# A second sum buffer, the last image summed on TensorE, and the merged taps made on ScalarE

## The chip, the cores and the metric

The kernel runs on all eight cores of one Trainium2 chip. Every core does nearly the same work on all eight images (its own first) and hands back its own image. The metric is the device time of the slowest core in microseconds: before the change the median of three runs is 557.61 us (553.27, 557.61 and 562.0).

## The reference, cut to what matters

Input is `x` of 8 images, 16 by 16 tokens, 192 channels, fp32. Four layers follow, each with a residual. The change lies in the third:

```
x = x + L0_conv(gn(x))            # Haar bands, gates, 1x1
x = x + L1_conv(gn(x))            # attention with relative positions, 12 heads, 256 tokens
t = tokens(x)
t = t + L2_attn(ln(t))            # this layer
t = t + L2_ffn(ln(t))             # quantised MLP, 192 -> 768 -> 192
t = t + L3_attn(ln(t)); t = t + L3_ffn(ln(t))     # own image only

# L2_attn, query q (tokens x 192), 12 heads of 16 channels, 9 taps
dw   = depthwise conv over tokens, 9 taps, of q
key  = grouped pointwise (16 x 16 per head) of dw + pw_b
w    = softmax over 9 taps of (key * q) @ ak_w + ak_b
v    = q @ pt_w + pt_b
out  = sum over 9 taps of w[head, tap] * v[token + tap - 4]

# L2_ffn needs, before its first matmul, over all tokens: the absolute maximum of
# ln(t) for each channel (for its scales), so it starts when the last image is done.
```

## The kernel before, in words

The five compute queues (PE, ACT, DVE, POOL, and SP for transfers) each run one instruction list, written out by hand. Attention of all eight images runs as 96 heads in a software pipeline of steps `i` from -12 to 110; `hooks` hangs other work on a step (lines 350 to 359 hold the step numbers), and after the last step `follow` (line 394) goes through the one list `SLIDING` (line 363), of which each engine takes the entries it has a function for, in the list's order. So an entry's place in the list sets what waits behind it on every engine that has a part in it. Hooks of one step run in the order in which they are given.

For image `b` of layer 2, in halves of 128 tokens (`half = 2b, 2b+1`):
- `norm` (DVE, L2239), `turn` (PE, L1229) and `copy_norm` (ACT, L1707) make the transposed query `qpad`.
- Images 0 to 4 have six of the nine taps multiplied by ACT (L1718) and added by POOL (L872 to L879), and `pointwise` on PE (L1246, L1247). Images 5 to 7 use `part` (`convolve`, L1263), 18 matmuls an image with weights in which tap and pointwise are merged. These weights, `merged_all`, are made by `merge_taps` at step 90 on DVE (L2257), 18 instructions.
- `gate` (DVE, L2247) multiplies by the query. `turn_norm(5)` on PE, step 101, waits for the gate of image 3 (`sp_ca`).
- `kernels` (PE, L1275), `maxima` (DVE, L2265, L2266), `exponents` (ACT, L1726) and `weights` (DVE, L2275 to L2277) make the tap weights of two images at a time.
- `values` (PE L1286, ACT L1734) stores the values to memory; `load_windows` on SP (L708) loads, for each half, nine shifted copies (864 KB) into one of four window buffers, and waits until that buffer's last half was summed.
- `slide` (`weigh_values`, DVE, L2304) multiplies a window by the weights. The nine products are then summed: the first half of images 0 to 2 by DVE (L2312) into the one buffer `osum`, which POOL adds to the residual (L898); the first half of images 3 to 7 by PE with identity matmuls (`sum_window`, L1298, L1299), copied back by ACT (`copy_sum`, L1740); the second half of every image by POOL (`second`, L893 to L905).
- `finish` (DVE L2322 to L2328, POOL L916, L917), `final_norm` (ACT, L1764), `final` (PE L1334, ACT L1771) and `extremes` (DVE, L2334) are the norm of the next layer and its channel maxima. `quantise` on PE (`turn_weights`, L1311 to L1317) and ACT (`copy_weights`, L1778, L1781) turns the FFN's second weights; DVE then reads their maxima (L2352).

The wait around the buffer `osum` is, in `weigh_values`:

```
if st == 0:
    dve.wait_ge(sp_used, half + 1)
    dve.wait_ge(sp_added, adds(b - 1) + 3)
```

The second line waits for POOL's L898 of the image before.

## Time and profile before

| | before |
|---|---|
| median of 3 runs | 557.61 us |
| profiled execution, its own time | 555.0 us |
| its span (slowest core, core 2) | 553.4 us (the eight: 546.1 to 553.4) |
| PE busy | 420.9 us (76%) |
| DVE busy | 378.3 us (68%) |
| ACT busy | 238.9 us (43%) |
| POOL busy | 166.3 us (30%) |
| granted TensorE clock, mean | 0.830 of 2.4 GHz |
| the chain that ended last | PE 45%, DVE 27%, SP's queue 8%, issue 6%, ACT 5%, POOL 5%, DMA 3% |

Times are microseconds from the start of the span on core 2. The heads of attention end at about 290 us, layer 2 at about 404 us, and the FFN's maxima begin the next layer there. The change lies in 283 to 404 us. A busy share is an average over stages that different engines bound, so the chain of waits and the timelines of this stretch are what to read. "issue" in the chain is time for which the profile shows no awaited instruction.

### The profile page before, as it was taken

How to read it: one execution, taken by the hardware profiler on the slowest of the kernel's cores; microseconds unless marked ns; L12 is line 12 of the kernel's file. 1: busy time of each engine (PE TensorE's matmuls, PEld its weight loads, DVE VectorE, ACT ScalarE, POOL GpSimd, SP SyncE). 2: the span in 40 equal slices, each digit the busy share in tenths (PEclk: the TensorE clock that was granted, in tenths of full speed). 3: DMA queues.
4: the chain of work that ended last, by engine and by line, in shares of the span. 5: the costliest groups of instructions: out<-in, count | busy, mean ns of one | idle time of the engine just before them, and what ended most of it. 6: DMA issues, size and time to landing. Idle time of an engine off the chain costs nothing.

```text
span 553.4 us, 7438 instructions; the slowest of 8 cores (546.1 to 553.4 us)
## 1 busy us (share of the span) xinstructions
PE 420.9 (76%) x2509; PEld 306.3 (55%) x2509; DVE 378.3 (68%) x856; ACT 238.9 (43%) x491; POOL 166.3 (30%) x197
## 2 busy tenths in 40 slices
PE   3379899989796698899976699953718461865997
PEld 3243447369574566666854587952614151443896
DVE  5899637555786377877576589788376898864432
ACT  4354522152164358867853012122338760653331
POOL 4200114230106000555237826869400163000100
PEclk9657778788789799999998699978756866768799
DMA  5300005745676744330045534442000026500000
GB/s 139 95 1 1 0 0 172 237 136 163 218 229 174 161 122 125 96 96 2 17 165 199 157 147 153 145 182 74 1 0 0 1 62 168 170 1 0 2 2 14
DMA packets 36145, 52.96 MB, mean 96 GB/s; under 512 B 6374, under 2 KB 32060, under 8 KB 35084
## 3 DMA queue, kind: packets, MB, share of 16 engines
q1 hardware_dynamic: 34108, 48.95, 29.7%
q10 hardware_dynamic: 2000, 3.54, 2.1%
q8 instruction: 20, 0.33, 0.2%
q14 instruction: 17, 0.14, 0.1%
HBM read 37.42 MB, written 12.44 MB: 90 GB/s over the span
## 4 chain that ended last, share of the span: by engine, by line
PE 45%; DVE 27%; SPq 8%; issue 6%; ACT 5%; POOL 5%; DMA 3%; ACTq 0%; DVEq 0%; POOLq 0%
PE ps L1188 6%; PE ps L1203 4%; PE ps L1512 3%; SPq L598 3%; PE ps L1263 3%; PE ps L1502 3%; PE ps L1246 3%; DVE arena L2427 2%; DVE nmx L1940 2%; PE ps L1029 2%; PE ps L1298 2%; SPq L586 2%; PE ps L1128 2%; DVE arena L2445 2%; PE ps L999 2%
## 5 line engine op out<-in xcount | busy, mean ns | idle before, releaser
L1940 DVE TENSOR_REDUCE nmx<-ps 128x2 f32<-128x512 f32 x96 | 63.2, 679 | 32.9 <-PE ps L968 32.5
L1536 ACT ACTIVATE arena<-ps 128x512 f32<-128x512 f32 x96 | 55.9, 588 | 50.7 <-PE ps L986 50.1
L968 PE MATMUL ps<-k_slot,q_slot 112*128 112x256 f32 x192 | 46.3, 332 | 9.9 <-DMA q_slot<-scr_relw_low 7.2
L986 PE MATMUL ps<-q_slot,k_slot 114*128 114x256 f32 x192 | 44.4, 317 | 2.0 <-DMA q_slot<-nmx_rows 1.1
L968 PEld LDWEIGHTS ps<-k_slot,q_slot 112*128 112x128 f32 x192 | 33.0, 211 | 18.9 <-DMA q_slot<-scr_relw_low 7.4
L1188 PE MATMUL ps<-arena,wqkv 96*96 96x512 f32 x64 | 37.1, 740 | 2.1 <-ACT arena L1608 2.1
L872 POOL TENSOR_TENSOR arena<-arena 96x256 f32<-96x256 f32 x30 | 22.7, 788 | 52.2 <-ACT arena L1718 52.2
L986 PEld LDWEIGHTS ps<-q_slot,k_slot 114*128 114x128 f32 x192 | 31.5, 202 | 7.7 <-ACT arena L1536 5.2
L2304 DVE TENSOR_TENSOR arena<-arena 128x1728 f32<-128x1728 f32 x16 | 31.2, 1969 | 0.0
L1718 ACT ACTIVATE arena<-arena,dw_sb 96x256 f32<-96x256 f32 x60 | 26.6, 497 | 0.1
L999 PE MATMUL ps<-arena 128*17 128x256 f32 x384 | 26.3, 393 | 0.0
L2583 DVE SCALAR_TENSOR_TENSOR res<-ps,arena,res 128x192 f32<-128x192 f32 x32 | 11.9, 413 | 20.2 <-PE ps L1512 20.2
L1298 PE MATMUL ps<-arena,ident 128*128 128x192 f32 x90 | 20.7, 399 | 6.2 <-DVE arena L2304 6.2
L1203 PE MATMUL ps<-arena,rel_bd 96*96 96x128 f32 x128 | 23.0, 353 | 2.5 <-DVE arena L2193 2.5
L1263 PE MATMUL ps<-arena 96*96 96x256 f32 x108 | 24.3, 378 | 0.0
L797 POOL TENSOR_TENSOR gsm<-gsm,negh 96x8 f32<-96x8 f32 x4 | 7.0, 1742 | 57.5 <-DVE gsm L2049 57.5
L1188 PEld LDWEIGHTS ps<-arena,wqkv 96*96 96x96 f32 x64 | 12.2, 200 | 21.1 <-issue 20.5
L1203 PEld LDWEIGHTS ps<-arena,rel_bd 96*96 96x96 f32 x128 | 20.6, 195 | 6.0 <-issue 4.2
L1298 PEld LDWEIGHTS ps<-arena,ident 128*128 128x128 f32 x90 | 19.5, 243 | 6.7 <-DVE arena L2304 6.7
L1263 PEld LDWEIGHTS ps<-arena 96*96 96x96 f32 x108 | 17.4, 162 | 5.2
L893 POOL TENSOR_TENSOR arena<-arena 128x768 f32<-128x768 f32 x8 | 16.1, 2012 | 13.4 <-DVE arena L2304 13.2
L1512 PE MATMUL ps<-arena 128*128 128x192 f32 x96 | 19.3, 337 | 0.8 <-DVE res L2583 0.6
(345 smaller groups left out, 1035.8 us busy)
## 6 DMA issues: line engine op xcount, KB each, us to landing
arena<-v_rows SPq DMA_DIRECT2D x16, 864.0 KB, 5.2
q_slot<-scr_q_top SPq DMA_DIRECT2D x12, 192.0 KB, 4.0
k_slot<-scr_k_top SPq DMA_DIRECT2D x12, 192.0 KB, 3.3
arena<-in_L_ffn_w_dram SPq DMA_DIRECT2D x1, 2304.0 KB, 11.1
q_slot<-arena SPq DMA_DIRECT2D x18, 96.0 KB, 2.8
res<-in_x_dram SPq DMA_DIRECT2D x4, 384.0 KB, 6.1
v_rows<-arena SPq DMA_DIRECT2D x8, 192.0 KB, 2.0
arena<-in_L_ffn_w_dram SPq DMA_DIRECT2D x1, 1536.0 KB, 8.9
```

Source lines behind the costliest of these rows:

```text
L968: last = nc.tensor.matmul(ps[:, SCORE_BANKS[j % 3], st * S:(st + 1) * S], q[0:-2, st * P:(st + 1) * P], k[0:-2, :], start=True, stop=True)
L986: last = nc.tensor.matmul(ps[:, 2 + i % 2, tt * S:(tt + 1) * S], k[:, tt * P:(tt + 1) * P], q[:, :], start=True, stop=True)
L999: last = nc.tensor.matmul(ps[32 * n:32 * n + V1_WIDE, 4, 0:S], values(i // NH, tt, i % NH), probs[:, i % 8, tt * S:(tt + 1) * S], start=tt ...
L1188: last = nc.tensor.matmul(ps[0:CH, bank, :], wqkv[0:CH, k, at:at + CH], xn[0:CH, k, n * BLK:(n + 1) * BLK], start=k == 0, stop=k == KC - 1)
L1203: last = nc.tensor.matmul(o, rel_bd[:, int(what == "rw"), i:i + IMG, :].rearrange("p k n -> p (k n)"), rhs, start=True, stop=True)
L1263: last = nc.tensor.matmul(ps[0:CH, CONV_BANK[b], kc * S:(kc + 1) * S], merged_all[:, kc, k, :], qpad[0:CH, kc, b, k:k + S], start=k == 0, ...
L1298: nc.tensor.matmul(bank, ident[:, :], windows[2 * b % 4][:, k, :], start=k == 0, stop=False)
L1512: last = nc.tensor.matmul(ps[:, 4 + e % 2, t * C:(t + 1) * C], m_hb[:, m % 4, t * P:(t + 1) * P], m_w2[:, m, :], start=m == ch[0], stop=m ...
L1536: nc.scalar.activation(probs[:, i % 8, :], ps[:, 2 + i % 2, :], ACT.Exp).then_inc(a.p_ready, 1)
L1718: last = nc.scalar.activation(taps[:, kc, n, :], qpad[0:CH, kc, b, n:n + S], ACT.Identity, scale=dw_sb[:, kc, n:n + 1])
L1940: vec.tensor_reduce(mine, ps[:, SCORE_BANKS[j % 3], :].rearrange("p (t s) -> p t s", s=S), AX, ALU.max, negate=True).then_inc(a.mx_ready, 1)
L2304: vec.tensor_tensor(by_head, by_head, kern[:, half, :, :].rearrange("p h k -> p k h").unsqueeze(3).to_broadcast([P, KW, NH, D]), ALU.mult) ...
```

## The change

1. `osum` becomes two buffers, used in turn; DVE's L2312 waits for POOL's add of two images before, not of the one before.
2. `merge_taps` leaves DVE's step 90. ACT does the 18 multiplications, two a step, in steps 91 to 99. `part` waits for nine signals.
3. In steps: half 3's slide moves from step 102 to 104, image 4's pointwise from 103 to 109 (behind the first `part`), the second `kernels` from 104 to 103.
4. `exponents` of the third and fourth pair stand ahead of `values 6` and of the PE sum of image 4.
5. PE sums the second half of image 7 too; POOL's `second 7` is gone. ACT copies both halves back at once. `SWAPPED` says that images 4 to 6 load and slide their second half first; image 7 is now in natural order.
6. ACT's `copy_weights` moves from behind `sum 7` to the end of the list. The small matmuls of L1314 write banks 2 and 3, not 5. DVE's L2352 (`turned`) moves ahead of the last two `extremes`; PE waits for `copy_weights` before it turns the first weights.
7. In `finish`, DVE's L2327 (times -1) is gone; POOL's L917 becomes two tensor_scalars of 128x1.

```diff
-        osum = view(k_at[0] + WIN, P, [C])
+        osum = [view(k_at[0] + WIN + 5 * C * i, P, [C]) for i in range(2)]
...
-        POINT_AT, GATE_AT = (64, 76, 88, 100, 103), (65, 77, 89, 101)
+        POINT_AT, GATE_AT = (64, 76, 88, 100, 109), (65, 77, 89, 101)
...
-        KERN_AT, MAXIMA_AT, EXPONENTS_AT, WEIGHTS_AT = (85, 104), (86, 105), (87, 106), (89, 108)
+        KERN_AT, MAXIMA_AT, EXPONENTS_AT, WEIGHTS_AT = (85, 103), (86, 105), (87, 106), (89, 108)
...
-        HALVES_AT = (92, 95, 101, 102)
-        MERGE_AT = (90,)
+        HALVES_AT = (92, 95, 101, 104)
+        MERGE_AT = tuple(range(91, 91 + KW))
...
-        SUMMED, SWAPPED = 3, 4
+        SUMMED, SWAPPED = 3, range(4, 7)
...
-                   ("values", 6), ("exponents", 2), ("weights", 2), ("second", 3), ("part", (7, 0)), ("range", 1), ("gate", 6), ("finish", 2),
-                   ("part", (7, 1)), ("part", (7, 2)), ("slide", 9), ("slide", 8), ("second", 4), ("values", 7), ("sum", 3), ("gate", 7),
-                   ("kernels", 3), ("final_norm", 0), ("final_norm", 1), ("finish", 3), ("sum", 4), ("maxima", 3), ("exponents", 3),
+                   ("exponents", 2), ("values", 6), ("weights", 2), ("second", 3), ("part", (7, 0)), ("range", 1), ("gate", 6), ("finish", 2),
+                   ("part", (7, 1)), ("part", (7, 2)), ("slide", 9), ("slide", 8), ("second", 4), ("values", 7), ("sum", 6), ("gate", 7),
+                   ("kernels", 3), ("final_norm", 0), ("final_norm", 1), ("finish", 3), ("maxima", 3), ("exponents", 3), ("sum", 8),
...
-                   ("slide", 12), ("second", 6), ("final_norm", 4), ("extremes", 2), ("sum", 6), ("extremes", 3), ("finish", 5), ("slide", 15),
-                   ("final", 4), ("slide", 14), ("final_norm", 5), ("second", 7), ("final", 5), ("finish", 6), ("sum", 7), ("extremes", 4),
-                   ("extremes", 5), ("finish", 7), ("quantise", 0), ("final_norm", 6), ("final_norm", 7), ("final", 6), ("final", 7),
-                   ("extremes", 6), ("extremes", 7)]
+                   ("slide", 12), ("second", 6), ("final_norm", 4), ("extremes", 2), ("sum", 12), ("extremes", 3), ("finish", 5), ("slide", 14),
+                   ("slide", 15), ("final", 4), ("sum", 14), ("extremes", 4), ("finish", 6), ("final_norm", 5), ("final", 5), ("sum", 15),
+                   ("quantise", 0), ("final_norm", 6), ("extremes", 5), ("finish", 7), ("final", 6), ("turned", 0), ("final_norm", 7), ("final", 7),
+                   ("extremes", 6), ("extremes", 7), ("copy", 0)]
...
-                pool.tensor_tensor(bnst[:, tiles, 1], bnst[:, tiles, 0], rstd[:, tiles], ALU.mult).then_inc(ln2f.rstd_ready, 1)
+                for t in (2 * b, 2 * b + 1):
+                    last = pool.tensor_scalar(bnst[:, t, 1:2], mv[:, t, 0:1], rstd[:, t:t + 1], -1.0, ALU.mult, ALU.mult)
+                last.then_inc(ln2f.rstd_ready, 1)
...
+            def merge_taps(k):
+
+                act.wait_ge(att.st_ready, NH * 7)
+                for kc in range(KC):
+                    last = nc.scalar.activation(merged_all[:, kc, k, :], pw_t[:, kc, :], ACT.Copy, scale=dw_sb[:, kc, k:k + 1])
+                last.then_inc(sp_merged, 1)
...
-                        dve.wait_ge(sp_added, adds(b - 1) + 3)
+                        after(dve, sp_added, adds(b - 2) + 3 if b > 1 else 0)
...
-                dve.wait_ge(sp_added, adds(b + 1))
+                dve.wait_ge(sp_added, adds(min(b + 1, NB - 1)))
...
-                vec.tensor_scalar(bnst[:, tiles, 0], mv[:, tiles, 0], -1.0, None, ALU.mult)
```

## Rows read from the trace of the kernel before

**Rows 1.** Chain that ended last, 302 to 310 us: start us, us, what.

```profile
302.13 7.00 issue
309.12 1.06 PE ps L1229 x4
```

**Rows 2.** Timeline of DVE, 283 to 309 us; idle before and its releaser in brackets.

```profile
283.21 3.30 DVE L2257 TENSOR_SCALAR arena<-pw_t,dw_sb 96x96 f32<-96x96 f32 x18
...
306.62 1.62 DVE L2312 TENSOR_REDUCE arena<-arena 128x96 f32<-128x864 f32 x1 [7.17 <-POOL res L898]
308.16 0.86 DVE L2247 SCALAR_TENSOR_TENSOR arena<-ps,pw_b,arena 96x256 f32<-96x256 f32 x2
```

**Rows 3.** Busy us (x instructions) of PE, PEld, DVE, ACT, POOL; PEclk, DMA share, GB/s.

```profile
40.00:100.00 60.00, 56.38 (x175) 28.49 (x174) 41.58 (x95) 22.61 (x39) 11.97 (x7) 0.76 0.13 40
...
302.00:310.00 8.00, 1.00 (x6) 0.88 (x6) 3.38 (x4) 0.00 (x0) 7.69 (x9) 0.65 0.41 117
310.00:316.00 6.00, 6.00 (x20) 4.31 (x19) 4.03 (x6) 0.59 (x1) 5.70 (x6) 0.62 0.99 280
316.00:330.00 14.00, 14.00 (x84) 12.06 (x83) 10.38 (x22) 2.13 (x4) 3.95 (x5) 1.00 0.39 140
```

**Rows 4.** Timeline of PE, two of its waits for DVE.

```profile
294.30 0.66 PE L1009 MATMUL ps<-ident,o_raw 128*128 128x128 f32 x2 [1.98 <-DVE o_norm L1964]
...
333.98 0.64 PE L1229 MATMUL ps<-ident,useg 128*96 128x128 f32 x4 [0.96 <-DVE useg L2239]
```

**Rows 5.** Timeline of ACT, 290 to 343 us.

```profile
290.11 0.59 ACT L1561 ACTIVATE o_t_att<-ps 96x512 f32<-96x512 f32 x1
290.58 3.30 ACT L1718 ACTIVATE arena<-arena,dw_sb 96x256 f32<-96x256 f32 x8
...
342.14 0.62 ACT L1754 ACTIVATE arena<-ident,arena 96x96 f32<-96x96 f32 x2
```

**Rows 6.** Timeline of POOL, 293 to 306 us.

```profile
293.95 6.07 POOL L872 TENSOR_TENSOR arena<-arena 96x256 f32<-96x256 f32 x6 [11.84 <-ACT arena L1718]
...
303.51 1.79 POOL L893 TENSOR_TENSOR arena<-arena 128x768 f32<-128x768 f32 x1
```

**Rows 7.** Timeline of POOL, two of the eight L900.

```profile
306.48 0.99 POOL L900 TENSOR_TENSOR arena<-arena 128x384 f32<-128x384 f32 x1
...
369.11 6.31 POOL L900 TENSOR_TENSOR arena<-arena 128x384 f32<-128x384 f32 x1
```

**Rows 8.** Window transfers, L708, 16 of them, from issue to landing.

```profile
DMA to landing us min/median/max: 4.0/5.2/6.4
```

**Rows 9.** Chain that ended last, 355 to 361 us.

```profile
355.22 1.77 PE ps L1275 x16
356.99 2.94 PE ps L1298 x18
...
360.62 0.46 ACT arena L1726
```

**Rows 10.** Timeline of DVE: the maxima's last instruction of the last pair.

```profile
357.66 0.61 DVE L2266 TENSOR_TENSOR arena<-ps,arena 128x432 f32<-128x432 f32 x1
```

**Rows 11.** Chain that ended last, 388 to 404 us.

```profile
388.95 5.02 PE ps L1298 x18
...
403.22 0.42 DVE arena L2352
```

**Rows 12.** Timeline of ACT: the weight copies.

```profile
396.63 1.53 ACT L1778 ACTIVATE arena<-ps,arena 128x384 bf16<-128x384 f32 x3 [1.97 <-PE ps L1317]
```

**Rows 13.** Groups by line and shape, 275 to 405 us: busy, mean ns, idle before.

```profile
L2327 DVE TENSOR_SCALAR bnst<-mv 128x2 f32<-128x2 f32 x8 | 5.7, 706 | 0.3
L917 POOL TENSOR_TENSOR bnst<-bnst,rstd 128x2 f32<-128x2 f32 x8 | 2.6, 328 | 0.6
L2328 DVE TENSOR_SCALAR veps<-mv 128x2 f32<-128x2 f32 x8 | 1.3, 157 | 0.0
```

**Rows 14.** POOL's tensor_scalar of line 849: duration ns min/median/max.

```profile
L849 POOL TENSOR_SCALAR merged<-pw_t,dw_sb x6: 523/528/540, 169.8 to 172.4; 96x96 f32<-96x96 f32 x6
```

More of the change, by code:

```diff
@@ L367, in conv_attn_hybrid_kernel @@
+                   ("part", (7, 1)), ("part", (7, 2)), ("slide", 9), ("slide", 8), ("second", 4), ("values", 7), ("sum", 6), ("gate", 7),
+                   ("kernels", 3), ("final_norm", 0), ("final_norm", 1), ("finish", 3), ("maxima", 3), ("exponents", 3), ("sum", 8),
                    ("weights", 3), ("final", 0), ("slide", 11), ("final", 1), ("slide", 10), ("second", 5), ("final_norm", 2),
-                   ("final_norm", 3), ("finish", 4), ("sum", 5), ("extremes", 0), ("extremes", 1), ("slide", 13), ("final", 2), ("final", 3),
@@ L369, in conv_attn_hybrid_kernel @@
-                   ("slide", 12), ("second", 6), ("final_norm", 4), ("extremes", 2), ("sum", 6), ("extremes", 3), ("finish", 5), ("slide", 15),
-                   ("final", 4), ("slide", 14), ("final_norm", 5), ("second", 7), ("final", 5), ("finish", 6), ("sum", 7), ("extremes", 4),
-                   ("extremes", 5), ("finish", 7), ("quantise", 0), ("final_norm", 6), ("final_norm", 7), ("final", 6), ("final", 7),
-                   ("extremes", 6), ("extremes", 7)]
+                   ("final_norm", 3), ("finish", 4), ("sum", 10), ("extremes", 0), ("extremes", 1), ("slide", 13), ("final", 2), ("final", 3),
@@ L374, in used @@
         def used(half):
-            return half + 1 if half // 2 < SWAPPED else half if half % 2 else half + 2
+            return half + 1 if half // 2 not in SWAPPED else half if half % 2 else half + 2
         def adds(b):
@@ L728, in _ @@
             sp.wait_ge(v_stored[(NB - 1) % 2], 16 * (NB // 2))
-            for half in (2 * NB - 1, 2 * NB - 2):
+            for half in (2 * NB - 2, 2 * NB - 1):
                 load_windows(half)
@@ L897, in sum_values @@
                     pool.wait_ge(sp_sum, b + 2)
-                    pool.tensor_tensor(first, osum, first, ALU.add).then_inc(sp_added, 1)
+                    pool.tensor_tensor(first, osum[b % 2], first, ALU.add).then_inc(sp_added, 1)
                 pool.wait_ge(sp_added, n + 2)
@@ L1348, in _ @@
             pe.wait_ge(f_w1q, 1)
+            pe.wait_ge(f_w2t_ready, 4)
             pe.wait_ge(ln2f.ut_ready, ln2f.first + NB + 2)
@@ L1735, in copy_values, with copy_sum @@
                   .then_inc(sp_vpad, 1)
-            def copy_sum(b):
-                act.wait_ge(sp_summed, b + 1 - SUMMED)
-                nc.scalar.activation(res[:, 2 * b, :], ps[:, 2 + b % 2, 0:C], ACT.Copy).then_inc(sp_first, 1)
+            def copy_sum(half):
+                b, tiles = half // 2, 1 + half % 2
+                if b == NB - 1 and tiles == 1:
+                    return
+                act.wait_ge(sp_summed, b - SUMMED + tiles)
+                nc.scalar.activation(res[:, 2 * b:2 * b + tiles, :], ps[:, 2 + b % 2, 0:tiles * C].rearrange("p (t c) -> p t c", c=C),
+                                     ACT.Copy).then_inc(sp_first, 1)
+            def merge_taps(k):
[3 more added lines that the diff above has]
+                last.then_inc(sp_merged, 1)
             attention(att, 0, NB, prob_t, lambda b: q_slot[b % 3][KR:KR + 2],
@@ L1780, in copy_weights @@
                       .then_inc(f_w2t_ready, 1)
-                nc.scalar.activation(f_s2row[:, :], ps[:, 5, 0:C], ACT.Copy).then_inc(f_w2t_ready, 1)
+                nc.scalar.activation(f_s2row.rearrange("p (k c) -> p k c", k=KC), ps[:, 2:4, 2 * C:2 * C + CH], ACT.Copy).then_inc(f_w2t_ready, 1)
             follow(turn=copy_norm, exponents=kernel_exponents, values=copy_values, sum=copy_sum, round=round_w2, final_norm=final_norm,
-                   final=final_copy, quantise=copy_weights)
+                   final=final_copy, copy=copy_weights)
             load_table(ACT.Gelu)
@@ L2250, in gate_query @@
                 last.then_inc(sp_ca, 1)
-            def merge_taps(_):
-                dve.wait_ge(att.st_ready, NH * 7)
-                for kc in range(KC):
-                    for k in range(KW):
-                        last = vec.tensor_scalar(merged_all[:, kc, k, :], pw_t[:, kc, :], dw_sb[:, kc, k:k + 1], None, ALU.mult)
-                last.then_inc(sp_merged, 1)
             def kernel_maxima(nb):
@@ L2309, in weigh_values @@
                         dve.wait_ge(sp_used, half + 1)
-                        dve.wait_ge(sp_added, adds(b - 1) + 3)
+                        after(dve, sp_added, adds(b - 2) + 3 if b > 1 else 0)
                     part = slice(st * CH, (st + 1) * CH)
-                    last = vec.tensor_reduce(osum[:, part], windows[2 * b % 4][:, :, part].rearrange("p k c -> p c k"), AX, ALU.add)
+                    last = vec.tensor_reduce(osum[b % 2][:, part], windows[2 * b % 4][:, :, part].rearrange("p k c -> p c k"), AX, ALU.add)
                     if st:
```

29 lines of the change are left out of this document (16 added, 13 removed).

## The prediction

> **What bounds the kernel now.** I read the chain of waits first, then the timelines of DVE, PE, POOL and ACT over 283 to 404 us, then the busy table for the clock. No single engine binds this stretch; it is a relay, and three places in it matter.
>
> First, the chain holds a hole of 7.00 us on PE before the turn of image 5, L1229, at 309.12 us [rows 1]. The profile names nobody, but the code does: that turn waits for the gate of image 3 (L2247), and DVE did the gate only at 308.16, behind its sum L2312, which stood still 7.17 us for POOL's add L898 [rows 2]. POOL in turn was busy with the tap adds of image 4 until it began that image's sum at 303.51 [rows 6]. So one buffer, `osum`, chained DVE to POOL and PE to DVE. Second, from 309 to 360 us PE is without a gap but one of 0.96 us [rows 4], and DVE nearly so: here the chain goes through PE. Third, from 365 us on POOL's own sums are the chain, up to the sum of image 7 on PE, the small norms and the last maxima at 403.6 [rows 7, 11].
>
> **Part 1, the head of the stretch (buffer, merges).** With two buffers the sum of image 1 waits for nobody: -7.17 us of DVE. The wait is not abolished but moved by one image: image 2's sum waits for image 0's add on POOL. What is late next is therefore the gate's own input, PE's pointwise of image 3, which ended at 302.13 [rows 1].
>
> The merges leave DVE: 18 in 3.30 us [rows 2]. That lets DVE deliver the normalised heads that PE waited 1.98 us for at 294.30 [rows 4]. On ACT a merge is an activation of 96x96; the nearest row is L1754, two in 0.62 us [rows 5], so 0.31 each, 5.6 for 18. Two of them stand before every head's exponents from step 92. Four steps of merges come before the copy L1561 at 290.11 that PE's projection needs [rows 5]; their 2.5 us fall partly into ACT's waits for PE, and I charge 0.6 (bounds 0 and 2.5). So PE gains 1.98 - 0.6 = 1.4 us, the pointwise ends at 300.7, the gate (0.86) at 301.6, and L1229 starts there, not at 309.12: **7.5 us**.
>
> Seven steps of merges (14 x 0.31 = 4.3 us) come before the last tap multiplication of image 4, which ended at 293.9 [rows 5]; taking half of it as hidden, POOL starts 2.4 us later, at about 296.3 (bounds 0 and 4.3). POOL's adds of that image ended at 303.5, so 305.9. DVE now runs a slide over them (half 3, at about 303.2). How slide and POOL mix is seen in L900: 0.99 us where no slide runs, 6.31 beside two slides [rows 7]. POOL stands still while a slide runs. That adds one slide, 1.9 us: 307.8. Pointwise of image 4 was moved behind image 5's first part and reaches PE at about 308.8, so the cover is 1 us. Image 0's sum on POOL ends at 313.9, where DVE's `finish 0` arrives at 313.2: 0.7 us of DVE, which PE does not see at once. Image 1's sum ends near 321, its reader comes at 324. SP: the window of half 5, and behind it the FFN's four weight loads, wait for POOL's first adds of image 0, some 4 us later than before (310); the window lands after 4.0 to 6.4 us [rows 8], by 317, for use at 318.
>
> **Part 2, 302 to 365 us.** After the hole PE ran at a clock of 0.65 and 0.62 for 7.0 us of work; from 316 on at 1.00, the upper of the two levels [rows 3]. Without the hole there is no idle time for it to fall in: those 7.0 us cost 4.4 at the upper level (2.4 GHz), a gain of 2.6, of which I take **2.3**, since instruction gaps don't scale (bounds 0 and 2.6). The Trainium skill, page "TensorE: Matmul & The Clock Gate", section "What's actually happening", says that idleness throttles the array and activity releases it; by that rule the gain is the 2.6, by a clock that falls whatever PE does it is 0. The trace agrees with the rule here.
>
> The 0.96 us wait for the norm of image 7 goes: DVE reaches it at 323.0 and PE at 323.3. **1.0**. So `kernels 3` starts 10.8 us earlier than its 355.22 [rows 9], if DVE keeps up; its own shift by then is 10 to 11. Then the order: DVE's maxima ended at 358.27 [rows 10], but ACT's exponents started at 360.62 [rows 9], behind the copy of a PE sum that ran in 356.99 to 360.3. With the exponents ahead they start at once: **2.4**. The same edit for the third pair gives 0.5 on DVE, which PE hides. The tap weights and slide 11 come 13.2 us earlier, near 349.7. (Before, slide 11 ended 4.3 us ahead of the L900 at 369.11 [rows 7]; the distances below count from that end.)
>
> Window transfers must follow: half 10 is loaded once PE has summed half 6, at about 344.3, landing at 349.5 (348.3 to 350.7) [rows 8]; slide 10 wants it at 351.5. Half 14 is loaded after PE's sum of half 10, about 8 us behind slide 11, lands 5.2 later, and is wanted 14.2 behind. Both are covered, by 2 and by 1 us.
>
> **Part 3, the tail.** POOL's sums of images 5 and 6 stay, with the same slides over them, so up to the final turn of image 5 the distances are as before, 22 to 24 us behind slide 11. POOL's `second 7` is gone, but it was off the chain: from 388.95 that goes through PE's sum of image 7 [rows 11]. In its place PE sums half 14 early, in its idle time, and half 15 where half 14 stood: 5.02 us [rows 11], the same price at the same low clock. That part of the change I cost at nothing. Behind it: ACT's weight copies, 1.53 for three and 0.34 for the fourth [rows 12], leave the way of the last norms, -1.9; L2352 goes ahead of the maxima, -0.4 [rows 11]. POOL's two tensor_scalars for one L917: that cost 0.33 in the mean [rows 13], the only tensor_scalar on POOL takes 0.53 at 96x96 [rows 14]. So the pair costs 0.2 to 0.8 more, and one that has one element a row is nearer to L917's: 0.3. **-2.0**.
>
> L2327 takes 0.706 in the mean against 0.157 for its twin L2328 right behind it, of the same shape [rows 13]. Read as its own cost, its removal would save up to 5.7 us over eight images. But it is the first of the two to meet a busy POOL, in whose breaks it ends, and L2328 steps into its place; I take 0.1 each, off the chain. The Trainium skill, page "SBUF — State Buffer", section "Who interferes with whom", has DVE's two-port instructions and POOL holding one shared port pair in turn, each fully blocking the other; by it L2328 inherits the wait, and by the bare row the sum would be some 4 us better.
>
> **The sum.** 7.5 + 2.3 + 1.0 + 2.4 + 2.0 = 15.2 us. The profiled execution took 555.0 (span 553.4), so it would take 539.8. It stands 2.6 below the median of the three runs; taken from the median, 557.6 - 15.2 = **542.4 us**.
>
> **Rivals.**
> (a) *POOL becomes the bound.* Merges on ACT at 0.36 apiece with no idle time to hide in, and slides that no longer wait but hold POOL up. For it: cover of 1 us at the pointwise, 0.7 already missing at `finish 0`, L900's 6.31. Against it: POOL is busy for only 3.95 us of 316 to 330 [rows 3] and can catch up. Price: 4.3 instead of 2.4 and 2 to 3 more on DVE, so 4 to 5 of the 15.2: 547.
> (b) *A window is late.* Cover of 1 to 2 us at halves 5, 10 and 14; landing varies by 2.4 [rows 8]. Price 1 to 3 us: 543.5 to 545.5.
> (c) *The clock gives more.* PE's sum of half 15 comes 3.5 us after the sum of 14 instead of behind 8 us of idleness; if it runs at the upper level, 5.0 becomes 2.9 and the turns behind it shrink too: 539.5.
> (d) *The change does not do what it says*: something other than `osum` holds the gate or image 5's turn, for instance POOL's tap adds through another semaphore. Then only 5 to 6 us of the later parts come: 552. Against it: L2312 names L898.
> (e) *Slower.* In 40 to 100 us PE is 94% busy and yet has a clock of 0.76 [rows 3]: density does not buy the upper level. The packed stretch would be 44.5 us of PE (301.6 to 346.1) at 1.00. At 0.76 it takes 58.6, and 1 us of the 15.2 is left; at 0.745 nothing is, and from there on the change loses; at 0.72 it takes 61.8, +17.3 against -15.2: 560. Against it: 316 to 330 is wholly busy at 1.00 [rows 3].
>
> **Chances.** Forecast (540 to 545, with (b) in it) 0.55; (c) 0.14; (a) 0.20; (d) 0.07; (e) 0.04. A measurement of this kernel tells 2%, 11 us, from no change; that line is 546.4. Faster by more: the forecast, (c) and a little of (a), 0.71; slower 0.03; the rest 0.26. The range takes in (c) with 2 us for the spread of runs and the far side of (a): 537 to 550.
>
> **What would show it.** In the new profile: L2312 with no wait for L898; L1229 within 1 us of L2247 and clock near 1.00 in the next 15 us; L1726 of the last pair right behind L2266; slide 11 13 us earlier; from there to L2353 36 to 37 us instead of 38.8. Wrong if L2312 of image 2 or `finish 0` waits for POOL by over 1 us (a), a slide waits for L708 (b), or L1263 takes over 0.3 us apiece in the packed stretch (e).

## The result and the profile after

The changed kernel takes 549.8 us (median of 20 runs), the one before 555.7 (20 runs); the ratio is 0.9906, 95% interval [0.9881, 0.9932]. That is 5.2 us where 15.2 were forecast: inside the range of 537 to 550 by 0.2 us, on the side of "no change" by 2%, and for another reason than the forecast gave. The forecast counted from 557.6, the median of three runs; from 555.7 it would have been 540.5. The profiled execution took 549.4 us, span 547.8 on core 7. All ratios compare only executions in which neither die of the chip had a lower granted clock than the other.

Line numbers moved with the change: the gate was L2247 and is L2263, the slide was L2304 and is L2312, DVE's sum was L2312 and is L2320.

To see where the time went I cut every core's span at five instructions that both kernels have and took the median over the eight cores. The head runs from the first pair's tap weights (last instruction: L2277 before, L2285 after) to the turn of image 5 (L1229, now L1231); the middle from there to the last pair's weights (the same line again); the tail from there to the first reduction behind all extremes (L2353, now L2363); the rest is everything behind it, code that the change did not touch.

```
us                 head    middle   tail    rest
before             27.62   52.79    41.19   149.84
after              20.45   55.17    38.84   152.87
measured           -7.2    +2.4     -2.4    +3.0
forecast           -7.5    -5.7     -2.0     0.0
```

**The head came.** PE (start us, us, engine, line, operation, tiles, count, idle time before and its releaser) turns image 5 1.0 us behind the pointwise; the hole of 7.00 us [rows 1] is gone:

```profile
298.27 0.59 PE L1249 MATMUL ps<-arena,pw_t 96*96 96x256 f32 x2
299.88 0.61 PE L1231 MATMUL ps<-ident,useg 128*96 128x128 f32 x4 [1.01 <-issue]
...
302.75 2.76 PE L1265 MATMUL ps<-arena 96*96 96x256 f32 x12
310.74 2.93 PE L1031 MATMUL ps<-wproj,o_t_att 96*128 96x192 f32 x8 [5.22 <-ACT o_t_att L1565]
313.45 2.77 PE L1248 MATMUL ps<-arena,merged 96*96 96x256 f32 x6
...
318.85 1.47 PE L1288 MATMUL ps<-pt_t,arena 96*128 96x192 f32 x8
```

**The middle has a new hole**, in the same rows: 5.22 us ahead of L1031, the projection of image 7. It waits for ACT's copy of the normalised heads, and ACT's timeline shows what stood ahead of that copy:

```profile
300.59 0.59 ACT L1711 ACTIVATE arena<-ps 96x512 f32<-96x512 f32 x1 [3.02 <-PE ps L1231]
309.64 0.56 ACT L1730 ACTIVATE arena<-arena 128x432 f32<-128x432 f32 x1 [8.46 <-DVE arena L2274]
310.11 0.58 ACT L1565 ACTIVATE o_t_att<-ps 96x512 f32<-96x512 f32 x1
```

L1730 are the exponents of the second pair, step 106; the copy is step 107. Its input was in PSUM at 302.9 (L1022), but ACT sat 8.46 us in front of the exponents, which waited for DVE's maxima:

```profile
301.19 1.95 DVE L2312 TENSOR_TENSOR arena<-arena 128x1728 f32<-128x1728 f32 x1
303.07 1.64 DVE L2320 TENSOR_REDUCE arena<-arena 128x96 f32<-128x864 f32 x1
304.63 3.81 DVE L2255 TENSOR_SCALAR useg<-res,mv,rstd 128x192 f32<-128x192 f32 x2
308.36 0.59 DVE L2273 TENSOR_REDUCE arena<-ps 128x48 f32<-128x432 f32 x1
308.99 0.61 DVE L2274 TENSOR_TENSOR arena<-ps,arena 128x432 f32<-128x432 f32 x1
...
311.36 2.22 DVE L2285 TENSOR_TENSOR arena<-arena 128x432 f32<-128x432 f32 x1
```

DVE was never idle, but the norm's pair L2255 took 3.81 us here and 0.66 at 293.21. POOL's timeline explains it:

```profile
295.94 5.25 POOL L872 TENSOR_TENSOR arena<-arena 96x256 f32<-96x256 f32 x6 [15.02 <-ACT arena L1722]
...
301.83 2.60 POOL L876 TENSOR_TENSOR arena<-arena 96x256 f32<-96x256 f32 x2
304.50 1.40 POOL L879 TENSOR_TENSOR arena<-arena 96x256 f32<-96x256 f32 x2
305.86 1.80 POOL L893 TENSOR_TENSOR arena<-arena 128x768 f32<-128x768 f32 x1
```

While the slide ran, POOL's pair L876 was the stretched one (2.60 against 1.40 for L879); then L879 and L893 ran at full speed, and the first of the norm's two instructions, begun at 304.63, took 3.14 us and ended with L893, where its like takes 0.38 in the median. The Trainium skill, page "SBUF — State Buffer", section "Who interferes with whom", says that a DVE instruction in a two-port mode and POOL contend for one port pair, which the first to issue holds for the whole instruction while the other is fully blocked. By these rows either engine does hold up the other, but DVE stood behind three of POOL's instructions in a row, not one, and experiment 7 has a case in which the first to start was not the one to hold.

In the kernel before, ACT had the same order, with a wait as long, and it cost nothing:

```profile
319.18 0.56 ACT L1726 ACTIVATE arena<-arena 128x432 f32<-128x432 f32 x1 [8.30 <-DVE arena L2266]
319.64 0.58 ACT L1561 ACTIVATE o_t_att<-ps 96x512 f32<-96x512 f32 x1
```

PE was busy all the while [rows 3, 310 to 316], with the pointwise of image 4 among its work. The change put that pointwise at step 109, behind the projection: it took the cover away. And the hole cost more than itself, as the busy table (its columns as in rows 3) shows:

```profile
303.50:310.70 7.20, 2.01 (x10) 1.20 (x8) 6.54 (x6) 1.05 (x2) 6.89 (x10) 0.75 0.21 47
310.70:316.00 5.30, 5.26 (x14) 4.38 (x15) 4.94 (x11) 0.00 (x0) 5.00 (x6) 0.50 0.89 240
316.00:330.00 14.00, 14.00 (x70) 11.21 (x69) 13.78 (x24) 1.57 (x3) 13.56 (x12) 0.95 0.74 189
```

Behind the hole PE ran 5.3 us at a granted clock of 0.50, the lower level (1.2 GHz): L1031 took 2.93 us, and 1.47 in the kernel of experiment 4, which has no hole there. DVE and POOL are full in 316 to 330, 13.78 and 13.56 us of 14, where they had 10.38 and 3.95 [rows 3].

**The exponents ahead and the tail came.** The chain of the last pair has no gap left between its maxima and its exponents, where 2.4 us lay [rows 9, 10]; the tail's last sum takes 4.44 us where 5.02 stood [rows 11]:

```profile
350.87 1.78 PE ps L1277 x16
352.68 0.62 DVE arena L2273
353.32 0.62 DVE arena L2274
353.96 0.57 ACT arena L1730
...
382.69 4.44 PE ps L1301 x18
...
393.21 1.29 DVE arena L2341 x2
```

**The rest lost 3 us** although its code is the same; experiments 5 and 6 look for the cause.

### The profile page after: what moved, and what is told of

Read it like the earlier page. It is cut to its first block, busy times and chain, and to the rows that moved or that the text cites. A ratio compares the mean times of both kernels' runs of the same rounds, so it can differ in the third digit from the quotient of the medians.

```text
span 547.8 us, 7470 instructions; the slowest of 8 cores (540.9 to 547.8 us)
## 1 busy us (share of the span) xinstructions
PE 423.5 (77%) x2529; PEld 313.8 (57%) x2529; DVE 378.4 (69%) x830; ACT 244.6 (45%) x509; POOL 164.9 (30%) x200
## 4 chain that ended last, share of the span: by engine, by line
PE 45%; DVE 26%; SPq 8%; ACT 6%; POOL 5%; DMA 5%; issue 4%; ACTq 0%; DVEq 0%; POOLq 0%
PE ps L1190 5%; PE ps L1265 4%; PE ps L1205 4%; PE ps L1516 3%; SPq L598 3%; PE ps L1506 3%; PE ps L1248 3%; PE ps L1031 2%; DVE arena L2437 2%; PE ps L1288 2%; SPq L586 2%; DMA q_slot<-nmx_rows 2%; SPq L610 2%; PE ps L988 2%; PE ps L1001 2%
## 5 line engine op out<-in xcount | busy, mean ns | idle before, releaser
L988 PE MATMUL ps<-q_slot,k_slot 114*128 114x256 f32 x192 | 45.6, 324 | 4.2 <-DMA q_slot<-nmx_rows 3.0
L970 PEld LDWEIGHTS ps<-k_slot,q_slot 112*128 112x128 f32 x192 | 34.3, 219 | 13.7 <-issue 4.7
L872 POOL TENSOR_TENSOR arena<-arena 96x256 f32<-96x256 f32 x30 | 21.8, 764 | 56.1 <-ACT arena L1722 56.1
L1190 PE MATMUL ps<-arena,wqkv 96*96 96x512 f32 x64 | 34.0, 686 | 2.3 <-ACT arena L1612 2.1
L2312 DVE TENSOR_TENSOR arena<-arena 128x1728 f32<-128x1728 f32 x16 | 32.5, 2048 | 0.9 <-DMA arena<-v_rows 0.9
L1301 PE MATMUL ps<-arena,ident 128*128 128x192 f32 x108 | 22.0, 366 | 6.8 <-DVE arena L2312 6.8
L1301 PEld LDWEIGHTS ps<-arena,ident 128*128 128x128 f32 x108 | 20.8, 218 | 7.3 <-DVE arena L2312 7.3
L1031 PE MATMUL ps<-wproj,o_t_att 96*128 96x192 f32 (+1 forms) x64 | 15.0, 386 | 9.5 <-ACT o_t_att L1565 9.5
```

The source lines that it names most:

```text
L970: last = nc.tensor.matmul(ps[:, SCORE_BANKS[j % 3], st * S:(st + 1) * S], q[0:-2, st * P:(st + 1) * P], k[0:-2, :], start=True, stop=True)
L988: last = nc.tensor.matmul(ps[:, 2 + i % 2, tt * S:(tt + 1) * S], k[:, tt * P:(tt + 1) * P], q[:, :], start=True, stop=True)
L1190: last = nc.tensor.matmul(ps[0:CH, bank, :], wqkv[0:CH, k, at:at + CH], xn[0:CH, k, n * BLK:(n + 1) * BLK], start=k == 0, stop=k == KC - 1)
L1301: nc.tensor.matmul(bank, ident[:, :], windows[half % 4][:, k, :], start=k == 0, stop=False)
L2312: vec.tensor_tensor(by_head, by_head, kern[:, half, :, :].rearrange("p h k -> p k h").unsqueeze(3).to_broadcast([P, KW, NH, D]), ALU.mult) ...
```

## The experiments

Ratios are to the kernel before, run on the same chip, with the 95% interval. "Changed" is the kernel after the change.

```
us (medians of 8 cores)        head   middle  tail   rest    ratio
1 second buffer alone          23.80  50.43   40.76  153.65  0.9938 [0.9907, 0.9968]
2 changed, merges on DVE       23.20  52.36   38.80  152.90  0.9941 [0.9884, 0.9998]
3 changed, steps of before     19.57  58.14   38.73  152.90  0.9954 [0.9920, 0.9988]
3b both of 2 and 3             22.52  50.44   38.02  153.07  0.9884 [0.9840, 0.9929]
4 changed, exponents at 108    21.45  51.88   38.24  153.12  0.9840 [0.9798, 0.9881]
4b the same, pointwise at 108  21.34  51.67   39.60  153.80  0.9867 [0.9828, 0.9906]
7 exponents at 108, DVE order  21.40  50.08   39.33  153.51  0.9827 [0.9795, 0.9860]
8 as 7, merges on DVE          22.45  47.53   39.59  153.94  0.9851 [0.9798, 0.9903]
```

**1. The buffer alone**, in the kernel before:

```diff
-        osum = view(k_at[0] + WIN, P, [C])
+        osum = [view(k_at[0] + WIN + 5 * C * i, P, [C]) for i in range(2)]
-                        dve.wait_ge(sp_added, adds(b - 1) + 3)
+                        after(dve, sp_added, adds(b - 2) + 3 if b > 1 else 0)
```

> The kernel before with the second sum buffer and its later wait, and nothing else. H (the moves of steps opened the hole, the buffer alone has none, since image 4's pointwise still stands ahead of the copy): DVE's 7.2 us stall goes, the turn of image 5 starts about 6 us earlier and PE stays covered: 6 to 8 us less than before, ratio 0.986 to 0.989, better than the whole change. R (the gain of the head is lost downstream whatever the steps are): 1 to 3 us, ratio 0.995 to 0.998.

Head 3.8 us shorter, middle 2.4, tail 0.4; the rest is 3.8 longer, and the ratio of 0.9938 keeps 3.4 us of it, between the two expectations. Up to the end of the tail the first one holds (6.6 us). So the buffer is half of the head's gain, and with it alone the middle gets a share of part 2: seven cores of eight have no wait over 1.05 us in the middle. The eighth, core 0, waits 2.3 us at the pointwise, as in 3b below.

**2. The merges back on DVE**, all else as changed (one group at step 90, one signal instead of nine):

```diff
-        MERGE_AT = tuple(range(91, 91 + KW))
+        MERGE_AT = (90,)
...
-                            (MERGE_AT, merge_taps)))
...
+                        last = vec.tensor_scalar(merged_all[:, kc, k, :], pw_t[:, kc, :], dw_sb[:, kc, k:k + 1], None, ALU.mult)
```

> The changed kernel with the merges back on DVE at step 90, in one go. If the merges on ACT were worth the 1.4 us that I gave them: 1 to 2 us slower than the changed kernel, ratio 0.993. If their worth is undone by POOL starting its tap adds 2.4 us later (which holds off the norm of image 6 on DVE): equal or faster by up to 2 us, 0.987 to 0.990.

Against the changed kernel the head is 2.75 us longer and the middle 2.8 shorter, an even exchange; the ratio's interval is too wide to choose between the two expectations. On ACT the merges free DVE early and hold up the tap multiplications that POOL waits for (15.02 us of waiting at L872 above, 11.84 before [rows 6], 11.8 to 12.9 here). POOL's lateness is paid in the middle: PE's wait at L1031 is 2.5 to 4.0 us over the eight cores here, and 3.7 to 5.6 in the changed kernel.

**3. The steps of before in the changed kernel** (pointwise back to 103, where it covers ACT's order), and 3b, the same with the merges on DVE:

```diff
-        POINT_AT, GATE_AT = (64, 76, 88, 100, 109), (65, 77, 89, 101)
+        POINT_AT, GATE_AT = (64, 76, 88, 100, 103), (65, 77, 89, 101)
-        KERN_AT, MAXIMA_AT, EXPONENTS_AT, WEIGHTS_AT = (85, 103), (86, 105), (87, 106), (89, 108)
+        KERN_AT, MAXIMA_AT, EXPONENTS_AT, WEIGHTS_AT = (85, 104), (86, 105), (87, 106), (89, 108)
-        HALVES_AT = (92, 95, 101, 104)
+        HALVES_AT = (92, 95, 101, 102)
```

> The changed kernel with three step numbers as before: image 4's pointwise at 103, the second kernels at 104, half 3 at 102. H: no wait for the copy L1565 over 1 us, but the pointwise may wait 1 to 3 us for POOL's tap adds, which end at 305.9 here: 4 to 7 us less than the changed kernel, ratio 0.978 to 0.983. R: as the changed kernel within 1 us, 0.989 to 0.992.

> The changed kernel without its two halves of part 1 that I now suspect: the merges back on DVE at step 90, and the three step numbers as before. Theory S (the merges on ACT make POOL's tap adds late, POOL was the cover that I counted on, and either order of steps then opens a hole on PE: at L1031 behind ACT's exponents, or at image 4's pointwise behind POOL): no wait of PE over 1.5 us between the turn of image 5 and the last pair; turn of image 5 to last weights 47.5 to 48.5 us against 52.8 before and 55.2 in the changed kernel, weights 0 to the turn 23 to 24; 9 to 11 us less than before up to L2353, ratio 0.980 to 0.986. Theory T (the reordered lists of the third and fourth pair and the tail cost the middle its gain): as the changed kernel, 0.990, middle above 52.

The first has the worst middle of all, 58.14, where its expectation had 4 to 7 us less than in the changed kernel. PE's timeline, and POOL's below it, show the other side of the bargain:

```profile
304.01 2.85 PE L1248 MATMUL ps<-arena,merged 96*96 96x256 f32 x6 [6.51 <-issue]
```

```profile
292.73 7.65 POOL L872 TENSOR_TENSOR arena<-arena 96x256 f32<-96x256 f32 x6 [13.88 <-ACT arena L1722]
...
302.51 1.40 POOL L879 TENSOR_TENSOR arena<-arena 96x256 f32<-96x256 f32 x2
```

The pointwise starts at 304.0, with POOL's last add of its input (303.9): with merges on ACT the pointwise cannot stay at 103. With them on DVE (3b) it can on half of the cores: the middle is 48.2 to 48.5 us on four, as expected, and 52.4 to 53.3 on the others, so that the ratio, 0.9884, misses the expected 0.980 to 0.986. PE and POOL of core 2, one of the long ones:

```profile
308.37 1.51 PE L1248 MATMUL ps<-arena,merged 96*96 96x256 f32 x6 [2.29 <-issue]
304.92 3.35 POOL L879 TENSOR_TENSOR arena<-arena 96x256 f32<-96x256 f32 x2
```

and POOL of core 0, a short one:

```profile
296.81 1.40 POOL L879 TENSOR_TENSOR arena<-arena 96x256 f32<-96x256 f32 x2
```

On the long cores POOL's last adds stand still under DVE's slide of half 3 (305.06 on core 2) and the pointwise waits 2.3 us for them, with the low clock behind it; on the short ones they take their 1.40 us, and the clock stays at 1.00. So with the merges on ACT the steps had to move, and the moved steps open the hole at L1031.

**4. The copy ahead of the exponents.** If ACT's order is the cause, one step is enough:

```diff
-        KERN_AT, MAXIMA_AT, EXPONENTS_AT, WEIGHTS_AT = (85, 103), (86, 105), (87, 106), (89, 108)
+        KERN_AT, MAXIMA_AT, EXPONENTS_AT, WEIGHTS_AT = (85, 103), (86, 105), (87, 108), (89, 108)
```

> The changed kernel, with the exponents of the second pair on ACT at step 108 instead of 106, so that the copy L1565 of step 107 goes ahead of them. Theory H (the gain was swallowed by a new hole on PE: 5.2 us waiting for L1565, which stood on ACT behind exponents that wait for DVE's maxima, and about 3 us of low clock behind it): L1031 starts near 306 instead of 310.7, DVE becomes the bound at once, with 2.7 us of slack before the third pair's maxima and 2.7 before the last finish, so 3 to 5 us less than the changed kernel, ratio to before 0.981 to 0.985. Theory R (DVE is late by itself: slide of half 3 and the norm of image 6, held off by POOL for 3.8 us, so PE would stand anyway): as the changed kernel, 0.990.

> The same kernel as e1, whose profile fell into a disturbed execution: the changed kernel with the second pair's exponents at step 108. S: L1031 without a wait, turn of image 5 to last weights 48 to 50 us, some 5 less than in the changed kernel, ratio 0.981 to 0.985. If DVE was late by itself: 54 to 55 us, 0.990.

It was run twice; the first ratio is 0.9896 [0.9826, 0.9967], and table and rows are of the second. In both the wait of L1031 is gone, on all cores. In the second the middle is 3.3 us shorter than in the changed kernel, at 51.9 and not at the 48 to 50 expected, and the ratio 0.984. The two ratios put the gain over the changed kernel at 0.6 and at 3.7 us, so it is less sure than the middle's. Then DVE is what PE waits for (PE's timeline, then DVE's, of that kernel):

```profile
321.99 3.83 PE L1265 MATMUL ps<-arena 96*96 96x256 f32 x12 [1.71 <-DVE arena L2263]
```

```profile
317.46 1.95 DVE L2312 TENSOR_TENSOR arena<-arena 128x1728 f32<-128x1728 f32 x1
319.44 1.63 DVE L2320 TENSOR_REDUCE arena<-arena 128x96 f32<-128x864 f32 x1
320.98 0.87 DVE L2263 SCALAR_TENSOR_TENSOR arena<-ps,pw_b,arena 96x256 f32<-96x256 f32 x2
```

The gate of image 4 stands behind a slide that nobody waits for yet. 4b, with the pointwise one step earlier as well:

> The changed kernel with image 4's pointwise at step 108, ahead of L1031 instead of behind it, so that it fills PE's wait for L1565. POOL's tap adds end at 305.9 and the first part at 305.5, so by S the wait shrinks from 5.2 us to under 1 and the pointwise runs in it at the upper clock: turn of image 5 to last weights 49 to 51 us, ratio 0.982 to 0.986.

The ratio is 0.9867 and the middle 51.67, both just outside what was expected and not to be told from 4; L1031 waits again, 0.3 to 2.1 us, less than in the changed kernel.

**5. Is the rest a matter of when it runs?** Over the profiles the rest takes 149.7 to 150.1 us or 151.4 to 154.4, and nothing between (two cores of 3b took 157 and 158; the first run of 4 is left out). Before, six cores of eight had 149.8 (five in a second profile of it); of the changed kernel's none. The test delays the same code a little, by repeating a reduction whose result doesn't change (each of these kernels was executed once, on eight cores):

```diff
             step = f_step
+            for _ in range(2):
+                f_step(vec.tensor_reduce(uext[:, 0, :, NB - 1], u_t[:, :, (NB - 1) * S:NB * S], AX, ALU.max))
```

> The kernel before once more, for a second profiled execution. The code behind L2353 is nearly the same in all kernels, yet took 149.8 us on six of eight cores before and 151.4 to 154.2 in the changed kernel and in the buffer-only one. If this belongs to the change or to the shift in time: 149.8 on most cores again. If it belongs to the single execution: some other mix of 149.8 to 154 us.

> The kernel before with two more reductions of the last image's maxima on VectorE ahead of L2353, about 1.3 us. Theory 1 (the clock's changes fall elsewhere): fewer than five of eight cores keep the 149.8 us behind L2353, the rest go to 151 to 154. Theory 2 (the kernel before has something that the changed one lacks): 149.8 us on five or six cores, as in both profiles of the kernel before.

> The kernel before with one more reduction of the last image's maxima ahead of L2353, about 0.7 us of delay. With two more (1.3 us) the unchanged code behind L2353 took 153.2 to 153.8 us on all eight cores where it takes 149.8 on five or six of them without. Theory 1 (the time of this code depends on where the changes of the granted clock fall on it): the share of cores at 149.8 us differs again, and on those that leave it the stretch takes 151 to 154 us. Theory 2 (the added reductions themselves disturb this code): the cost grows with their number, about 1.8 us for one on every core.

> The kernel before with four more reductions ahead of L2353, about 2.6 us of delay. Theory 1 (the changes of the granted clock fall elsewhere): 151 to 154 us or again 149.8, no more than with two reductions. Theory 2 (the added reductions disturb this code, in proportion to their number): about 157 us on all cores.

```
kernel before with     tail     rest, lowest to highest      cores at 149.7 to 150.1
no delay               41.19    149.8 to 154.3               6 of 8 (again: 5 of 8)
one more reduction     41.85    153.9 to 154.4               0
two more               42.66    153.3 to 153.8               0
four more              44.09    150.0 to 152.3               3
```

A delay of 0.65 us costs 4.3 us behind it in the median; one of 2.9 us costs 0 to 2.5. Nothing that grows with the number of added instructions does that, and with four of them three cores are back at the old length. Busy tables of that stretch in two windows, cores at either length: before, core 3; one more, core 3; four more, core 1; and before, core 0, which has the long length without any delay:

```profile
398.81:458.81 60.00, 29.04 (x166) 17.68 (x166) 50.14 (x111) 33.68 (x41) 15.62 (x14) 0.70 0.19 50
458.81:548.60 89.79, 66.89 (x495) 52.45 (x495) 45.89 (x147) 31.99 (x73) 3.81 (x7) 0.80 0.11 31
```

```profile
401.87:461.87 60.00, 30.95 (x166) 19.05 (x166) 48.82 (x106) 34.09 (x41) 15.70 (x14) 0.67 0.15 42
461.87:556.10 94.23, 70.25 (x495) 55.14 (x495) 47.40 (x153) 32.12 (x73) 3.81 (x7) 0.76 0.13 35
```

```profile
404.66:464.66 60.00, 29.19 (x166) 17.74 (x166) 50.06 (x111) 33.80 (x41) 15.62 (x14) 0.70 0.16 47
464.66:554.60 89.94, 67.05 (x495) 52.54 (x495) 46.01 (x148) 32.00 (x73) 3.81 (x7) 0.80 0.12 33
```

```profile
393.73:453.73 60.00, 31.01 (x166) 19.17 (x166) 48.77 (x106) 34.06 (x41) 15.69 (x14) 0.67 0.18 50
453.73:547.99 94.26, 70.30 (x495) 55.15 (x495) 47.41 (x153) 32.05 (x73) 3.81 (x7) 0.76 0.10 30
```

The matmuls are the same 166 and 495; PE's busy time is 101.2 and 101.3 us in the tables of the long length and 95.9 and 96.2 in the others, at a granted clock of 0.67 and 0.76 instead of 0.70 and 0.80. Cores 3 and 0 of the kernel before ran the same code in one execution, and what differs is when the clock changed. Two microseconds of core 3, then of core 0, each 20.4 us behind the start of its rest:

```profile
419.20:421.20 2.00, 2.00 (x11) 0.91 (x10) 1.83 (x4) 2.00 (x4) 0.00 (x0) 1.00 0.00 0
```

```profile
414.20:416.20 2.00, 2.00 (x6) 0.65 (x5) 1.57 (x3) 1.77 (x4) 0.00 (x0) 0.50 0.00 0
```

The short core is back at the upper level there, the long one is not; the delayed cores of the tables have 1.00 (four more) and 0.50 (one more) at that place too. Theory 1 stands: what a stretch with holes in its PE work takes depends on where the clock's changes fall in it. The Trainium skill, page "TensorE: Matmul & The Clock Gate", section "What's actually happening", says that the account of PE's activity runs free of the kernel's start, so the point of a change depends on where in it the work lands. That would do this; the runs show that the changes move with the start, not by what rule.

**6. The same delays in the changed kernel.**

> The changed kernel with two more reductions of the last image's maxima on VectorE just ahead of L2363 (no result changes); the reductions of this line took about 0.64 us each, so 1.3 us of delay. Asked: why the code behind L2353/L2363, which nobody changed, took 149.8 us on most cores before and 152.9 after. Theory 1, the granted clock's changes fall on other stretches of the same code when the code runs some us earlier: a delay of 1.3 us moves this stretch to another of its values (149.8, 151.4, 152.2, 152.9, 153.8 or 154.2 us plus nothing; the delay itself lies ahead of it), on at least three cores. Theory 2, the changed kernel left something behind (a buffer, a queue) that this code pays for: 152.9 us on the same cores whatever the delay.

> As the run with two more reductions, with four, about 2.6 us of delay, half of what the change saved ahead of this stretch. Theory 1 (the clock's changes fall elsewhere): again another share of the cores at 149.8 us, and the clock of the last 60 us 0.86 on those and 0.81 on the others. Theory 2 (something left behind): 152.9 us on the same cores.

With two, two cores of eight reach 149.9 and the others have 152.2 to 153.5; with four, all have 152.9 to 153.5. The changed kernel can have the short length, so it left nothing behind. No delay that I tried gives it to all eight cores, and the slowest core is the time.

**7. Copy ahead of the exponents, and DVE's gates ahead of slides.**

```diff
-        SLIDING = [("stats", 7), ("values", 4), ("part", (5, 1)), ("finish", 0), ("slide", 4), ("part", (5, 2)), ("gate", 4), ("turn", 6),
-                   ("values", 5), ("slide", 5), ("part", (6, 0)), ("second", 2), ("norm", 7), ("gate", 5), ("turn", 7), ("finish", 1),
+        SLIDING = [("stats", 7), ("values", 4), ("part", (5, 1)), ("finish", 0), ("gate", 4), ("slide", 4), ("part", (5, 2)), ("turn", 6),
+                   ("values", 5), ("part", (6, 0)), ("norm", 7), ("gate", 5), ("slide", 5), ("second", 2), ("turn", 7), ("finish", 1),
```

> The changed kernel with its second pair's exponents one step later (step 108) and, on VectorE, gate 4 ahead of slide 4, and norm 7 and gate 5 ahead of slide 5 (its order alone). With step 108 alone PE waited 2.36 us at L1265 for gate 4, which stood behind slide 4, and the ratio to before was 0.984. Theory: this wait and the low clock that follows it go, and the stretch from the turn of image 5 to the last pair's weights takes 48.5 to 50.5 us instead of 51.9; time 1.5 to 3 us under the 547.7, ratio 0.979 to 0.982. Rival: VectorE is the bound of this stretch in any order, and the slide that was put off makes the last maxima late instead; 51.5 to 52.5 us, ratio 0.984.

The median middle is 50.08, 1.8 us less than in 4: on five cores 48.9 to 50.6, as the theory had it, on three 51.4 to 51.9, as the rival had. The ratio of 0.9827 can't be told from 0.984, but its interval lies below the changed kernel's. On core 4 PE has no hole at all between 301.7 and 344 us, but one of 1.88 us right behind, inside the middle; on the eight cores this wait is 1.6 to 2.3 us. The busy tables of both stretches, then PE's timeline:

```profile
301.70:344.00 42.30, 42.25 (x234) 35.40 (x234) 40.00 (x60) 7.72 (x14) 35.72 (x36) 1.00 0.53 178
344.00:351.30 7.30, 5.44 (x28) 5.44 (x29) 5.44 (x13) 2.64 (x6) 6.89 (x10) 0.77 0.76 249
```

```profile
345.86 2.35 PE L1277 MATMUL ps<-ak_bd,arena 96*128 96x108 f32 x16 [1.88 <-DVE arena L2263]
```

In the first stretch that is the clock that part 2 forecast; in the second the last pair's `kernels` wait for a gate of DVE. DVE and POOL still hold each other up on that core: the slide of half 3 takes 4.88 us there (1.95 in the changed kernel's rows above), and POOL's L895 right behind it 2.19, with 0.59 elsewhere. DVE's timeline, then POOL's:

```profile
303.05 4.88 DVE L2312 TENSOR_TENSOR arena<-arena 128x1728 f32<-128x1728 f32 x1
```

```profile
302.93 1.41 POOL L879 TENSOR_TENSOR arena<-arena 96x256 f32<-96x256 f32 x2
304.29 1.82 POOL L893 TENSOR_TENSOR arena<-arena 128x768 f32<-128x768 f32 x1
306.19 2.19 POOL L895 TENSOR_TENSOR arena<-arena 128x192 f32<-128x192 f32 x1
```

The slide began 0.12 us behind POOL's L879 here and stood still; on core 2 of 3b it began 0.14 us behind L879, ran in its usual 1.95 us, and POOL stood still. Which of the two starts first, by the profile's times, doesn't decide in these runs who is held up.

**8. The same with the merges on DVE** (edit of 2 and 7 together).

> The kernel with the second pair's exponents at step 108 and VectorE's gates ahead of its slides, whose ratio to before was 0.9827, with the merges back on VectorE (one group, step 90). Asked: whether giving the merges to ACT is worth anything once the wait at L1031 is gone. Theory: the twelve products on VectorE lie in the stretch ahead of the turn of image 5 and cost 1.4 to 2.8 us there (23.2 us where it is 21.4), POOL's sums come sooner, and nothing behind the turn waits for them: stretch behind it 49.5 to 50.5 us as with the merges on ACT, ratio 0.985 to 0.987. Rival: POOL, delayed by ACT's products, is what holds the stretch behind the turn, and with the merges on VectorE it takes 47.5 to 48.5 us: ratio 0.981 to 0.983, nothing gained by ACT's merges.

The rival's middle: 47.53, so 2.55 us less, for 1.05 more in the head. (The merges are eighteen products; the expectation's twelve is a slip.) Between the turn and the last pair's weights PE waits nowhere for more than 0.7 us, and the clock is 1.00 throughout, on all eight cores. Core 4:

```profile
296.60:344.20 47.60, 47.33 (x270) 40.46 (x271) 43.54 (x71) 10.35 (x20) 40.75 (x41) 1.00 0.58 186
```

The merges on ACT lose 1.5 us up to the tail even where the hole is gone; the ratios, 0.9851 and 0.9827, can't be told apart.

## Why the prediction missed

**Part 1, the head: right in its steps and, by luck, in its total.** 7.5 forecast, 7.2 measured. Its steps came, by the profile's times with 1.2 us added, since core 7 finished the first pair's weights at 280.3 and the profiled core before at 281.5: the turn of image 5 at 301.1 (forecast 301.6), POOL's first tap add at 297.1 (296.3), its last one done at 307.1 (305.9), half 3's slide over them at 302.4 (303.2). Its sizes were off and made up for each other. The row of 7.00 us is of core 2; in the same execution the wait at the turn is 4.0 to 5.1 us on cores 0, 3, 5 and 7. The buffer alone brought 3.8 us, where the figures of part 1 give 6.1 (309.1 less 303.0), and the merges 2.75 (experiment 2), where it had 1.4. The copy behind the merges cost more than the 0.6 charged: PE's wait for it in the head, 1.4 to 1.7 us before, is 2.7 to 3.2.

**Part 2, the middle: wrong**, -5.7 forecast, +2.4 measured. The step that failed first is the one sentence in which the moved pointwise "reaches PE at about 308.8" with a cover of 1 us. I followed what the pointwise waits for and not what now stood ahead of it on PE: the projection L1031. It waits for an ACT copy queued behind exponents that wait for DVE, an order that was there before, 8.30 us long, and was hidden by the very matmuls that the change moved away. The pointwise came at 313.45, though POOL was done at 305.9 (both on core 7's own time). From that hole follow the 0.50 of the clock, so the 2.3 us of the clock were not had here either; its premise, that without a hole there the clock stays at 1.00, was borne out by 8. The 1.0 us of norm 7's wait did go: L1231 has no wait there. The 2.4 us of the exponents ahead came as well: from the start of the last pair's `kernels` to the slide's was 7.65 us and is 5.46. So the two terms of order were right, and what stood against them was left out of the sum.

The hole is not all of that. The middle missed its forecast by 8.1 us. Of these, one step for the copy gave back 3.3 (experiment 4), DVE's gates ahead of its slides 1.8 (7), and the merges back on DVE 2.55 (8). Then the middle stands at 47.5, where 47.1 was forecast (52.8 less 5.7). So two more terms were put at nothing: PE's waits for gates that stand behind slides on DVE, without a reason, and DVE's waits for a POOL that the merges on ACT had made late, because POOL, busy for 3.95 us of 316 to 330, "can catch up". It was busy for 13.56 of them after the change.

**The rivals.** (d), at 552, came nearest in time, but only in time: its hole before the turn did go. (a), POOL as the bound at 547, had half of the mechanism. DVE and POOL are both full behind the hole, and POOL's adds stretched DVE's norm by 3.15 us, against 5.22 of waiting at L1031. I had POOL standing still under DVE's slides, never DVE under POOL's adds, and had no term for that. Of (e) nothing came: in experiment 8 the packed stretch ran at 1.00.

**Part 3, the tail: right in its total.** 2.0 forecast, 2.4 measured; of the rest of it rival (c) had a little (4.44 us for the last sum, between the 5.0 and 2.9 that it named). No run takes the tail's edits apart. L2327's wait was inherited only in part. The groups by line of 275 to 400 us:

```profile
L918 POOL TENSOR_SCALAR bnst<-mv,rstd 128x1 f32<-128x1 f32 x16 | 7.6, 491 | 0.8
...
L2335 DVE TENSOR_SCALAR veps<-mv 128x2 f32<-128x2 f32 x8 | 2.7, 333 | 0.3
```

L2335, the survivor of the pair, has 333 ns in the mean where it had 157 as second and the two had 863 together [rows 13]. That is 0.53 us of DVE for each image where 0.1 was taken; off the chain it changed little. POOL's pair takes 0.50 us on the chain, where L917 took 0.19: the 0.3 forecast.

**The rest: not in the sum at all**, +3.0 us. I took unchanged code to cost what it cost. Experiments 5 and 6 say that its length moves by up to 4.5 us with its start. In that sense the time before was a lucky one: six cores of eight at the shortest length. Every kernel that ends its tail sooner met this in the median, which is why the buffer alone, 6.6 us ahead at the end of its tail, is worth 3.4.

The sum as measured: -7.2 + 2.4 - 2.4 + 3.0 = -4.2 us, against 5.2 by the ratio; the last microsecond is within the scatter of single profiles (what lies ahead of the first cut, which no edit touches, has medians of 274.6 to 278.8 us over them, the first run of 4 again left out). What stays open: what sets the moments at which the clock changes, whether any order would give the rest its short length on all cores, and why the rest took 157 and 158 us on two cores of 3b.

## What to carry to other kernels

When work is moved on the engine that you want to keep busy, list what it was hiding: every wait beside it that cost nothing before, on any engine, is now due, together with the low clock behind it. An instruction that waits in an in-order queue should stand behind those whose inputs are already there; here two steps for the exponents of one pair took 3.3 us out of the middle, where the whole change had brought 5.2. When work is moved off one engine, ask whom the engine that gets it will make late: the merges on ACT won 2.75 us in the head and lost as much in the middle, through POOL and DVE. And a difference of under 1% can come from unchanged code that merely runs at another moment: cut the span into stages before reading the total, and shift the start by a harmless instruction or two to see how much is that.

## What the runs showed of the hardware

Delays of 0.65, 1.45 and 2.9 us ahead of 150 us of unchanged code changed its length by +4.3, +3.7 and +2.4 us in the median (from 149.8), with the granted clock of its last 90 us at 0.80 in two cores of the short length and at 0.76 in two of the long. DVE and POOL held each other up by whole instructions in either direction: a norm of 0.66 us took 3.81, behind three POOL instructions in a row; a slide of 1.95 took 4.88; a POOL add of 0.59 took 2.19. A 96x96 multiplication on ACT by a scale of each row took 0.38 us in the median; two in a row held the chain for 0.53, so each costs 0.27 in ACT's queue, where 0.31 was estimated from a row of two (0.62).
